# A graph-network kernel: new instruction orders, another form of the output sum, one tensor for all loads

## The edit

The load layout in HBM is new: x, the adjacency matrices and the weights, three tensors before, become one, in which each load is one contiguous block, in the order in which the loads are issued. That order is the same as before. The half of h2 is no longer added to x1 by nodes ahead of the turn: x1 itself is turned, h2 is added as VectorE reads the turned x1 out of PSUM, and the output is x1 + h2 + (tanh_z - 1)(h2 - n)/2. The copy of the turned sum by ScalarE and the addition of n/2 by VectorE are gone. The ReLU of the messages goes from VectorE to ScalarE. The lists of TensorE, ScalarE, VectorE and GpSimd have new orders, PSUM banks are given out anew, and four of the products with no use but to keep TensorE busy are left out. Parts of the diff:

```diff
+
+LOADED = ["x0", "adj0", "w1t", "x1", "adj1", "w1", "x2", "adj2", "x3", "adj3", "w2", "layer1", "conv2_a", "conv2_b", "ih"]
+WIDTH = {lot: LOADS[lot].stop - LOADS[lot].start if lot in LOADS else PT for lot in LOADED}
+LOAD_AT = {}
+for _name in LOADED:
+    LOAD_AT[_name] = P * sum(WIDTH[n] for n in LOAD_AT)
...
 KEPT_BANK = (3, 2)
-SEED_BANK = (2, 2)
-MSG_BANK = (5, 3)
-DIST_BANK = (3, 6)
-NMP_BANK = (1, 7)
-P1_BANK = (5, 1)
-P0_P2_BANK = (4, 5)
-R_BANK = (0, 3)
-Z_BANK = (4, 1, 0)
-HN_BANK = (3, 2)
-IN_BANK = (6, 7)
+SEED_BANK = (0, 0)
+MSG_BANK = (5, 0)
+DIST_BANK = (0, 4)
+NMP_BANK = (3, 0)
+P1_BANK = (4, 7)
+P0_P2_BANK = (3, 6)
+R_BANK = (5, 3)
+Z_BANK = (1, 5, 6)
+HN_BANK = (3, 6)
+IN_BANK = (4, 7)
 GRAM_BANK, BIAS_BANK = 1, 0
 WARM = 8
 
...
+            def rows(lot):
+                return lots[LOAD_AT[lot]:LOAD_AT[lot] + P * WIDTH[lot]].rearrange("(p n) -> p n", p=P)
+
             def load_x(a):
-                sp.dma_start(x_in[:, a], x_nodes[a // 2][:, pair_cols(a)]).then_inc(x_loaded[a], 16)
+                sp.dma_start(x_in[:, a], rows(f"x{a}")).then_inc(x_loaded[a], 16)
 
             def load_adj(a):
-                sp.dma_start(adj_in[:, a // 2, pair_graphs(a)], adj_t[a // 2][:, pair_cols(a)]).then_inc(adj_loaded[a], 16)
+                sp.dma_start(adj_in[:, a // 2, pair_graphs(a)], rows(f"adj{a}")).then_inc(adj_loaded[a], 16)
 
             def load_weights(lot):
-                sp.dma_start(w_raw[:, LOADS[lot]], weights[:, LOADS[lot]]).then_inc(raw_ready[lot], 16)
+                sp.dma_start(w_raw[:, LOADS[lot]], rows(lot)).then_inc(raw_ready[lot], 16)
...
             def kept_by_features(a):
-                pe.wait_ge(kept_nodes_ready, a + 1)
+                pe.wait_ge(eye_ready, 1)
+                pe.wait_ge(x1_ready, a + 1)
                 for j in range(2):
-                    last = nc.tensor.transpose(kept_ps(a)[:, graph(j)], kept_nodes[:, a % 2, j], eye[:])
+                    last = nc.tensor.transpose(kept_ps(a)[:, graph(j)], x1[:, a, j], eye[:])
                 last.then_inc(kept_done, 1)
             w1(0, 0)
             w1(0, 1)
             aggregate(1)
+            keep_warm(1)
             mean_square(0)
-            keep_warm(3)
             quadratic(1)
             w1(1, 0)
+            aggregate(2)
+            mean_square(1)
+            rms_rows(0)
             w1(1, 1)
-            rms_rows(0)
-            mean_square(1)
-            aggregate(2)
+            quadratic(2)
             w1(0, 2)
             w1(0, 3)
-            quadratic(2)
+            aggregate(3)
+            mean_square(2)
             rms_rows(1)
-            aggregate(3)
             pe.wait_ge(b1_mean_sq_ready, 1)
             w1(2, 0)
-            mean_square(2)
-            w1(2, 1)
+            quadratic(3)
             w1(1, 2)
             w1(1, 3)
-            quadratic(3)
+            rms_rows(2)
             pe.wait_ge(gram_ready, 1)
             w1(3, 0)
+            mean_square(3)
+            w1(3, 1)
+            w1(2, 1)
             w2(0, 0)
-            rms_rows(2)
+            rms_rows(3)
             w2(0, 1)
+            w2(1, 0)
+            pe.wait_ge(x1_ready, 1)
+            kept_by_features(0)
             w1(2, 2)
             w1(2, 3)
-            w2(1, 0)
-            w1(3, 1)
+            w1(3, 2)
+            w1(3, 3)
             w2(1, 1)
-            keep_warm(2, conv1_ps(0))
-            mean_square(3)
             keep_warm(4, conv1_ps(0))
             h2_by_features(0)
-            rms_rows(3)
-            pe.wait_ge(x1_ready, 1)
-            kept_by_features(0)
+            kept_by_features(1)
+            w2(2, 0)
             pe.wait_ge(x1_ready, 2)
             messages(0)
-            w1(3, 2)
-            w1(3, 3)
...
             conv2_p1_tap(0, 7)
-            pe.wait_ge(x1_ready, 4)
-            gather(0)
-            conv1(2)
-            conv1(3)
-            conv2_p0_tap(0, 6)
-            pe.wait_ge(dist_ops_ready, 1)
-            seeds(2)
             seeds(3)
+            pe.wait_ge(c1_ready, 4)
+            conv2_p1_tap(1, 0)
             conv2_p0_tap(0, 7)
-            r_of_nmp(0)
...
+            conv2_p2_tap(1, 4)
             conv2_p1_tap(1, 4)
-            conv2_p2_tap(1, 3)
+            pe.wait_ge(conv_sum_ready, 1)
+            gather(0)
             conv2_p1_tap(1, 5)
-            conv2_p2_tap(1, 4)
+            conv2_p2_tap(1, 5)
             conv2_p1_tap(1, 6)
-            conv2_p2_tap(1, 5)
+            conv2_p2_tap(1, 6)
             conv2_p1_tap(1, 7)
-            conv2_p2_tap(1, 6)
+            conv2_p2_tap(1, 7)
+            r_of_nmp(0)
+            conv2_p2_tap(1, 8)
             r_of_xc(0)
-            conv2_p2_tap(1, 7)
-            pe.wait_ge(dist_ops_ready, 2)
-            n_of_h2(1)
-            conv2_p2_tap(1, 8)
             pe.wait_ge(exp_ready, 2)
             n_of_nmp(0)
             pe.wait_ge(msg_sum_ready, 2)
+            gather(1)
+            n_of_xc(0)
+            pe.wait_ge(nmp_lo_ready, 1)
             r_of_h2(1)
-            n_of_xc(0)
+            z_of_nmp(0)
             r_of_nmp(1)
-            pe.wait_ge(nmp_lo_ready, 2)
+            z_of_xc(0)
+            r_of_xc(1)
+            pe.wait_ge(p1_ready, 2)
             n_of_nmp(1)
-            pe.wait_ge(conv_sum_ready, 1)
-            z_of_h2(0)
-            r_of_xc(1)
-            z_of_nmp(0)
+            pe.wait_ge(tanh_r_ready, 1)
+            z_of_h2(1)
             n_of_xc(1)
-            z_of_xc(0)
-            pe.wait_ge(p1_ready, 2)
-            z_of_h2(1)
-            pe.wait_ge(tanh_r_ready, 1)
+            z_of_nmp(1)
+            pe.wait_ge(conv_sum_ready, 2)
             z_of_h2(2)
-            z_of_nmp(1)
+            kept_by_features(3)
             z_of_nmp(2)
-            pe.wait_ge(gh_n_ready, 2)
-            kept_by_features(2)
-            kept_by_features(3)
             z_of_xc(1)
             z_of_xc(2)
...
-            def kept_copy(g):
-                act.wait_ge(kept_done, 2 * g + 2)
-                nc.scalar.copy(kept[:, g], bank[KEPT_BANK[g]][:]).then_inc(kept_ready, 1)
+            def message_relu(g):
+                act.wait_ge(msg_sum_ready, g + 1)
+                nc.scalar.activation(msg[:, g], msg[:, g], ACT.Relu).then_inc(msg_ready, 1)
...
                 nc.vector.tensor_tensor(h2_lo[:, a // 2, cols], h2[:, a // 2, cols], h2_hi[:, a // 2, cols].bitcast(F32),
                                         ALU.subtract).then_inc(h2_lo_ready, 1)
 
-            def kept_by_nodes(a):
-
-                dve.wait_ge(x1_ready, a + 1)
-                dve.wait_ge(h2_nodes_ready, 2 * a + 2)
-                need(dve, kept_done, a - 1)
-                nc.vector.scalar_tensor_tensor(kept_nodes[:, a % 2], h2_nodes[:, a], 0.5, x1[:, a], ALU.mult,
...
-            def message_relu(g):
+            def message_sum(g):
                 dve.wait_ge(b_msg_loaded, 16)
                 dve.wait_ge(msg_done, 2 * g + 2)
                 nc.vector.tensor_tensor(msg[:, g], by_graph(bank[MSG_BANK[g]][:]), b_msg_sb[:].unsqueeze(1).broadcast_to([P, PER, P]),
                                         ALU.add).then_inc(msg_sum_ready, 1)
-                dve.wait_ge(msg_sum_ready, g + 1)
-                nc.vector.tensor_scalar(msg[:, g], msg[:, g], 0.0, None, ALU.max).then_inc(msg_ready, 1)
...
-            def middle_of(g):
-
-                dve.wait_ge(n_ready, g + 1)
-                dve.wait_ge(kept_ready, g + 1)
-                nc.vector.scalar_tensor_tensor(kept[:, g], tanh_r[:, g], 0.5, kept[:, g], ALU.mult, ALU.add).then_inc(middle_ready, 1)
+            def kept_of(g):
+
+                dve.wait_ge(kept_done, 2 * g + 2)
+                dve.wait_ge(h2_ready, 2 * g + 2)
+                nc.vector.tensor_tensor(kept[:, g], bank[KEPT_BANK[g]][:], h2[:, g], ALU.add).then_inc(kept_ready, 1)
 
             def z_part(u):
                 g, cols = UNITS[u]
                 dve.wait_ge(tanh_z_ready, u + 1)
                 dve.wait_ge(h_n_ready, g + 1)
-                nc.vector.scalar_tensor_tensor(tanh_z[:, g, cols], tanh_z[:, g, cols], 0.5, h_n[:, g, cols], ALU.mult,
+                nc.vector.scalar_tensor_tensor(tanh_z[:, g, cols], tanh_z[:, g, cols], -1.0, h_n[:, g, cols], ALU.add,
                                                ALU.mult).then_inc(z_part_ready, 1)
 
             def output(u):
                 g, cols = UNITS[u]
                 dve.wait_ge(z_part_ready, u + 1)
-                dve.wait_ge(middle_ready, g + 1)
-                nc.vector.tensor_tensor(tanh_z[:, g, cols], tanh_z[:, g, cols], kept[:, g, cols], ALU.add).then_inc(out_ready, 1)
+                dve.wait_ge(kept_ready, g + 1)
+                nc.vector.scalar_tensor_tensor(tanh_z[:, g, cols], tanh_z[:, g, cols], 0.5, kept[:, g, cols], ALU.mult,
+                                               ALU.add).then_inc(out_ready, 1)
...
             even_products(1)
             odd_columns(1)
+            reset(0)
             even_columns(1)
             conv2_relu(1)
```

(219 more changed lines are left out.)

16 lines of the change are left out of this document (8 added, 8 removed).

## The program it belongs to

```python
h = relu(layernorm(x)); x1 = x + L0(h, adj)
h2 = relu(layernorm(x1)); out = x1 + L1(h2, adj)

def L0(x, adj):
    agg = epsilon * x + adj @ x
    h = silu(rmsnorm(agg @ W1 + b1) * rms_weight)      # 512 hidden features
    return h @ W2 + b2

def L1(x, mask):
    xc = x.T                                           # features x nodes
    h = relu(bn1(conv1(xc)))                           # 1 tap
    h = bn2(conv2(h))                                  # 17 taps
    x_conv = relu(h + xc).T
    s = x @ w_se.T + b_se                              # 3 seeds
    A = exp(-squared_distances(s)) * mask
    x_nmp = A @ relu(x @ w_msg.T + b_msg)
    gi = [x_conv, x_nmp] @ w_ih.T + b_ih; gh = x @ w_hh.T + b_hh
    r = sigmoid(gi_r + gh_r); z = sigmoid(gi_z + gh_z)
    n = tanh(gi_n + r * gh_n)
    return (1 - z) * n + z * x
```

## Baseline

| what | before |
|---|---|
| median time of 3 runs | 83.63 us |
| profiled execution, its time and its span on the slowest core | 84.05 us, 82.3 us |
| spans of the eight cores | 80.8 to 82.3 us |
| TensorE busy | 73.0 us (89%) |
| VectorE, ScalarE, GpSimd busy | 54.7, 44.3, 21.4 us |
| share of TensorE in the chain that ended last | 70% |
| read from HBM | 3.88 MB |

### Profiler output for the unedited kernel

How to read it: one execution, slowest core, us unless ns; L and a number is a source line. 1 busy time by engine, 2 the same in 40 slices (tenths; PEclk the granted TensorE clock), 3 DMA queues, 4 the chain that set the end, 5 groups by cost and what they waited for, 6 DMA issues and landing times.

```text
span 82.3 us, 1564 instructions; the slowest of 8 cores (80.8 to 82.3 us)
## 1 busy us (share of the span) xinstructions
PE 73.0 (89%) x484; PEld 65.7 (80%) x484; DVE 54.7 (66%) x165; ACT 44.3 (54%) x88; POOL 21.4 (26%) x39
## 2 busy tenths in 40 slices
PE   2999998939999999999999499999999999999800
PEld 2789695819889848999999399999999988788700
DVE  4846996586999999989752346508037309766980
ACT  4231152779598377999919969920201153633710
POOL 3086596298300671000450070000000060000000
PEclk9999999999999999999999999999999999999999
DMA  0987965891000000000000000000000000000033
GB/s 10 154 242 174 336 188 78 311 363 44 0 0 0 0 0 0 4 0 0 8 0 0 4 0 0 8 0 0 0 0 0 4 8 0 0 0 0 0 127 128
DMA packets 3032, 4.50 MB, mean 55 GB/s; under 512 B 464, under 2 KB 2000, under 8 KB 3024
## 3 DMA queue, kind: packets, MB, share of 16 engines
q1 hardware_dynamic: 2880, 4.39, 19.0%
q10 hardware_dynamic: 144, 0.01, 0.1%
HBM read 3.88 MB, written 0.52 MB: 54 GB/s over the span
## 4 chain that ended last, share of the span: by engine, by line
PE 70%; issue 9%; POOL 7%; DVE 6%; DMA 3%; ACT 2%; DVEq 0%; POOLq 0%
PE bank L325 13%; PE bank L326 13%; PE bank L329 13%; PE bank L400 9%; PE bank L391 7%; DMA x_in<-x_nodes 3%; PE bank L453 2%; PE bank L438 2%; PE bank L445 2%; POOL rms L1240 2%; POOL rstd L1227 2%; PE bank L408 2%; POOL adj_eps L1250 2%; PE bank L370 1%; DVE stats L950 1%
## 5 line engine op out<-in xcount | busy, mean ns | idle before, releaser
L325 PE MATMUL bank<-c_hi,w_hi 128*128 128x248 f32 (+3 forms) x52 | 15.4, 296 | 0.0
L326 PE MATMUL bank<-c_hi,w_lo 128*128 128x248 f32 (+3 forms) x52 | 14.8, 284 | 0.0
L329 PE MATMUL bank<-c_lo,w_hi 128*128 128x248 f32 (+3 forms) x52 | 14.8, 284 | 0.0
L1227 POOL TENSOR_TENSOR rstd<-var,minus_half 128x2 f32<-128x2 f32 x8 | 6.0, 748 | 19.2 <-DVE var L957 16.2
L325 PEld LDWEIGHTS bank<-c_hi,w_hi 128*128 128x128 f32 x52 | 9.8, 189 | 0.1
L326 PEld LDWEIGHTS bank<-c_hi,w_lo 128*128 128x128 f32 x52 | 9.8, 189 | 0.1
L337 PE MATMUL bank<-warm_x,warm_w 128*128 128x512 f32 (+1 forms) x23 | 8.5, 504 | 1.6 <-DVE warm_w L1110 1.6
L329 PEld LDWEIGHTS bank<-c_lo,w_hi 128*128 128x128 f32 x52 | 9.8, 189 | 0.0
L391 PE MATMUL bank<-agg,w_raw 128*128 128x256 f32 x32 | 8.5, 384 | 0.1
L742 ACT ACTIVATE v<-v,vec 128x256 f32<-128x256 f32 x16 | 7.6, 507 | 1.6 <-DVE v L989 1.6
L400 PE MATMUL bank<-w_raw,v 128*128 128x128 f32 x64 | 8.4, 275 | 0.0
(11 more groups left out here) (125 smaller groups left out, 164.7 us busy)
## 6 DMA issues: line engine op xcount, KB each, us to landing
w_raw<-weights SPq DMA_DIRECT2D x2, 544.0 KB, 11.3
w_raw<-weights SPq DMA_DIRECT2D x2, 384.0 KB, 9.3
x_in<-x_nodes SPq DMA_DIRECT2D x4, 128.0 KB, 5.0
adj_in<-adj_t SPq DMA_DIRECT2D x4, 128.0 KB, 4.9
w_raw<-weights SPq DMA_DIRECT2D x2, 256.0 KB, 5.5
w_raw<-weights SPq DMA_DIRECT2D x1, 258.0 KB, 4.7
out<-tanh_z SPq DMA_DIRECT2D x1, 256.0 KB, 2.1
out<-tanh_z SPq DMA_DIRECT2D x2, 128.0 KB, 1.8
```

The lines of the kernel that those rows point to most:

```text
L325: nc.tensor.matmul(out_ps, part(w_hi, name, block_), hi, start=first, stop=False)
L326: nc.tensor.matmul(out_ps, part(w_lo, name, block_), hi, start=False, stop=False)
L329: return nc.tensor.matmul(out_ps, part(w_hi, name, block_), lo, start=False, stop=last)
L1227: nc.gpsimd.tensor_tensor(rstd[:, a], var[:, a], minus_half[:], ALU.pow).then_inc(rstd_ready, 1)
```

## A guess before measuring

TensorE was taken to set the pace from about 20 us to its last product, so removed idle time counts: 83.63 - 1.3 (b2) - 0.9 (gather) - 0.3 (small holes) - 0.2 (end) + 0.3 (new waits) = 81.23 us; range 79.8 to 82.7 us.

## Measured

Change in run time: -1.1%.

The change made the kernel faster by 1.1%: 82.72 us (median of 9 runs, 82.50 to 83.39) against 83.65 us for the kernel before on the same chip, a ratio of 0.9892 with a 95% interval of 0.9865 to 0.9918. That is 0.93 us, where 2.4 us were forecast. Every ratio here, with its interval, is formed from the fast runs alone, without executions in a slower state of the chip, while the medians beside it take all runs, so a ratio is not the quotient of two medians and can differ from it by some tenths of a per cent.

What follows compares the result with a forecast made beforehand.

Steps and rivals of the forecast that it cites:

- The hole for b2: TensorE's wait from 16 to 20 us for the second inverse RMS, behind GpSimd's addition of b2: all 1.3 us counted as removed.
- The term for the gather: TensorE's 1.1 us wait ahead of the gather, between 40 and 50 us: moving the gather behind convolution taps gains 0.9 us.
- The small holes: Small TensorE holes: some 0.3 us should close, as VectorE loses four half-sums and the message ReLU and gains two additions.
- new waits: Cost of 0.3 us set against the gains, because ScalarE, busy 7.26 of 10 us from 40 to 50, takes the ReLU.
- The rival of the prediction: High and low halves reach the convolution late, TensorE waits about 3 us more: about 84.2 us; slower given 0.11.
- The end: Behind the last product: ScalarE's 0.59 us copy before the last tanh goes, VectorE's last links stay; 0.2 us at most.
- the layout: Contiguous load layout in HBM: the same bytes move in the same order, so it was given nothing.

## Review

### Why the prediction was wrong

The direction was right and the size was not: 81.2 us was forecast, with 79.8 to 82.7 us as the range, and 82.72 us was measured, just outside it. One term carries most of the error: with 0.15 us in place of 1.3 us the sum would have been 82.4 us.

**The hole for b2 was one core's, and the term of 1.3 us was close to nothing.** The prediction counted the whole wait of 1.3 us between 16 and 20 us as removed. The profile's page, its waits and its GpSimd timeline were all of the slowest of eight cores, and that core was the slowest because its b2 had landed late. On the other seven the addition of b2 started between 14.66 and 15.25 us, in a pause of GpSimd's, and TensorE stood 0.00 us from 16 to 20 us (median). With only that step moved, the kernel before took 83.08 us against 83.31 us, a ratio of 0.9982 (0.9956 to 1.0007): 0.15 us, not clear of zero, and not 1.3 us. The step that failed is the one from a wait on the profiled core to a wait of the kernel.

**The term for the gather, 0.9 us, was about right, but for a reason the prediction did not have.** It treated the 1.1 us that TensorE stood ahead of the gather (the product of A with the messages) as TensorE's own, to be had by moving the gather back. With the gather moved back on TensorE alone the kernel took 83.26 us against 83.31 us (ratio 0.9973, 0.9939 to 1.0007): the hole left its place, and 0.61 us of it came back ahead of the distances of group 1. The pace is set by ScalarE there. Its list held the high half of the gathered group (nmp_hi) ahead of the copies of conv1's results of pairs 2 and 3 (c_hi and c), so that the second group's convolution, the operands of its distances and their exponential all stood behind the first group's gather. The kernel before (core 4):

```profile
46.26 1.13 PE L453 MATMUL bank<-kernel_a,msg 128*128 128x128 f32 x8 [1.11 <-issue]
```

```profile
47.42 0.59 ACT L799 CAST nmp_hi<-bank 128x512 fp32r<-128x512 f32 x1 [0.80 <-PE bank L453]
47.91 1.03 ACT L769 ACTIVATE c_hi<-bank,bn_bias,bn_scale 128x256 fp32r<-128x256 f32 x2
```

In the kernel after (core 2) the high half of conv1 of pair 3 follows the exponential of group 0 at once:

```profile
46.99 0.60 ACT L794 ACTIVATE kernel_a<-bank 128x512 f32<-128x512 f32 x1
47.48 0.56 ACT L773 ACTIVATE c_hi<-bank,bn_bias,bn_scale 128x256 fp32r<-128x256 f32 x1
```

With the gather's parts on TensorE, ScalarE and VectorE all moved behind those copies, and nothing else of the change, the kernel before took 82.78 us against 83.50 us, a ratio of 0.9910 (0.9871 to 0.9948). This is the main cause of the measured gain: the gather of group 0 no longer holds up ScalarE's chain to the second group. The change has the same move, further back. Counted from the end of the first layer's last aggregation (the last product of adjacency and features), the last high half of conv1 comes after 29.23 us with the change and after 29.27 us with the move alone, where it came after 30.15 us before. In the change, and in five variants of it, the last product ends 28.31 or 28.32 us behind that half (medians), so that this half sets the end. No run takes the move alone out of the change; its share there is read from these times.

**The small holes did not close; they grew.** The prediction gave 0.3 us for them and took 0.3 us for new waits. From 20 to 36 us TensorE stands 1.23 us after the change and stood 0.53 us before (medians). Not all of these 0.7 us are lost time, for the change also leaves out two dummy products there: the dummies took 1.20 us before and take 0.72 us after, so that dummy and idle time together grew by 0.2 us. The prediction had no term for the dummies. One new wait is for x1 of pair 0, 0.64 us, since TensorE now turns x1 early and VectorE's list, full there (3.97 of 4 us), brings it 1.5 us later. Moving the turn back on TensorE gave 82.38 us against 83.31 us, the ratio of the change itself (0.9893); putting VectorE's residual ahead gave 0.9879, and in both the hole moved on to the turned h2 of that pair. Nor can the first layer's new order be called a loss: with its lists put back and the second layer's new ones kept, the kernel took 83.80 us against 83.38 us (ratio 1.0062). It brings x1 of pair 3 2.4 us earlier (37.45 and 39.88 us). With the old first layer the last high half of conv1 came 30.50 us after the last aggregation and not 29.23 us, and from there the two kernels take the same 28.32 us, so what this kernel loses against the change it loses ahead of that half. Which of the first layer's new orders brings it early is not shown.

**The rival of the prediction did not come true in its place.** It had the high and low halves come late to the convolution, for some 3 us (neither the 2.5 us of holes that the prediction counted nor twice that, as its words have it). After the change TensorE stands 0.03 us from 48 to 74 us. But there is no slack either: one copy of 0.5 us more on ScalarE ahead of the last high half of conv1 gave 83.28 us against 83.77 us, a ratio of 0.9941 where the change has 0.9892, and TensorE then stood 0.54 us for the low half.

**The end and the layout were right.** 0.2 us at most were given to the end; from the last product to VectorE's last output it is 1.93 us after and 2.05 us before. The contiguous load layout was given nothing; with three tensors put back the kernel kept its ratio, 0.9887 (0.9846 to 0.9928).

Put together with the measured sizes: 83.65 - 0.15 (b2) - 0.75 (gather, 0.9% of 83.5) - 0.12 (end) = 82.63 us, beside 82.72 us measured. The terms come from separate kernels and need not add up, and that they come this close is partly luck. From the last aggregation to the last product the profiled executions took 58.06 us before, 57.35 us with the gather's move alone and 57.55 us with the whole change, so the change is 0.2 us behind its own best part there; about as much (0.25 us) goes to two products that it puts behind that aggregation, the rows of pair 1's inverse RMS. What it gains ahead of that aggregation no run isolates: the aggregation's end lies anywhere from 18.4 to 19.1 us in kernels with the old first layer. The new output sum, the ReLU on ScalarE, the PSUM banks and the dummy products were not run by themselves.

### What to carry to other kernels

Before a wait is counted as gain, look for it on the other cores: the page shows the slowest core, and what made it the slowest may be one late load that most cores don't have. A hole in the busiest engine's list belongs to the chain that ends there; if the operation that waits also feeds an engine with a list in fixed order, it has to move in that engine's list too, or the hole comes back a few operations on. When an engine looks full, a single copy added on its neighbour tells whether it really has a backlog. And when the idle time of two kernels is compared, dummy products count with it: here the idle time from 20 to 36 us grew by 0.7 us, both together by 0.2 us.

### What the hardware showed that was not expected

A stall of TensorE can hide in its busy time. In the kernel after (core 2) two products in a row are 0.12 us apart, and each is drawn 0.28 or 0.29 us long, since they overlap in the pipeline:

```profile
48.73 0.28 PE L334 MATMUL bank<-h_hi,w_lo 128*128 128x256 f32 x1
48.85 0.29 PE L337 MATMUL bank<-h_lo,w_hi 128*128 128x256 f32 x1
49.17 0.36 PE L333 MATMUL bank<-c_hi,w_hi 128*128 128x264 f32 x1
```

The third starts 0.32 us behind the second. Of the 0.20 us beyond the usual distance the record shows 0.03 us as a gap, and the waits list nothing: this is the place where one more copy on ScalarE became a wait of 0.54 us.

The switch of ScalarE to the exponential stands in its chain with 1.28 us (kernel before, core 0):

```profile
44.60 1.28 ACT L790 ACT_TABLE_LOAD   x1
45.90 0.60 ACT L790 ACTIVATE kernel_a<-bank 128x512 f32<-128x512 f32 x1
```

The Trainium skill, page "ScalarE: Activation LUTs", section "What ACT_TABLE_LOAD costs", gives about 1283 ns for the load and about 1380 ns for a drain beside it. The trace agrees on the load, and the exponential starts 0.02 us after it; ahead of it the cast before (44.22 us, 0.37 us long) had ended 0.01 us earlier, so no drain of that length shows here.
